# Norm chain of q and k folded from 32 partitions x 394 columns to 64 x 198, with norm and g matmuls in two halves and a new order of the steps

## The chip, the cores and the metric

One core of one Trainium2 chip runs the whole program; the metric is the device time of one execution in microseconds. Fewer is better. The kernel before took 2285.57 us (median of 3 runs, 2282.22 to 2286.5).

## The reference, cut to what matters

A small vision transformer on 64 images of 224x224: patch embedding, a class token, one attention block with 16 heads of 16 features, one feed-forward block with spiking neurons.

```
h = concat([cls, patches(x) @ W.T + b])                 # (64, 197, 256)
z = layernorm(h)
q, k, v = silu(z @ Wq.T), silu(z @ Wk.T), silu(z @ Wv.T)   # 16 heads of 16
r_q, r_k = norm(q, axis=-1), norm(k, axis=-1)
scores = (q / (r_q + 1e-6)) @ (k / (r_k + 1e-6)).T
scores = scores * (r_q * q_scale) * (r_k * k_scale).T    # causal mask, softmax
h = h + (softmax(scores) @ v) @ Wo.T
y = square(relu(layernorm(h) @ W_fc.T)) @ W_proj.T
out = h + (sum of the spikes of 5 steps driven by y) / 5
```

The part that the change touches is the factor r / (r + 1e-6) that each q and k vector is multiplied by. It is one number for each token, each head, and q or k: 2 x 16 x 394 numbers for a pair of images.

## The kernel before

The program works on 32 pairs of images. A pair has T2 = 2 x 197 = 394 tokens, and nearly all its data lie with features on the 128 partitions and the 394 tokens along the columns. Every pair goes through some 55 kinds of steps, each on one engine. The table `STEPS_AT` gives each step a place; 32 places (`SLOTS`) make one turn of a loop, and a step at place x is done in the turn that is `x // 32` turns away from its pair's own. So one turn holds work of about five pairs: the feed-forward steps of one, the second half of the attention of the next, the first half of the one after, the projections of q, k and v of a later one, the embedding of the last. Sorting all steps by their place inside the turn gives one list, and each engine (TensorE, VectorE, ScalarE, GpSimd, SyncE's DMA queue) issues its own steps in that order. Semaphores carry the real dependences; an engine that waits holds up everything behind it.

PSUM has eight banks in four families: D (3 banks, all the large matmuls), S (2, scores), T (2, transposed scores) and O (1, outputs). Within a family a planner (`bank_uses`) gives each use the bank that is free first by the places in the table. The first matmul of a use waits until the last reader of the use before it has freed the bank.

The chain of the norm, for a pair: `square` (ScalarE, line 633) writes q² and k² into `sq` (4 groups of 128 features x 394 tokens). `norm_mm` (TensorE, line 481) multiplies them with 0/1 matrices `hrows`, four matmuls that add up in one bank of D to 32 rows (16 heads for q, 16 for k) of 394 tokens. `norm_out` (ScalarE, line 637) copies the 32 rows into `th`. `over_norm` (GpSimd, lines 864 to 895) takes 11 instructions for the square root: a seed, two Newton rounds of four, two additions. `recip` is one RECIPROCAL on VectorE (line 773), `gate` one product on GpSimd (line 901) that writes `g_sb`. `g_mm` (TensorE, line 487) spreads `g_sb` back to 128 features with `hcols`, one matmul for each of the four groups c. `q_hat` (VectorE, line 778) reads it, multiplies `s2` and frees the bank. After that the values are split into three bfloat16 parts (`part0_q`, `rest_q`, `part1_q` on ScalarE and VectorE, `part2_q` on GpSimd, line 919), and `restack` (SyncE, lines 393 and 395) copies the parts in 12 DMAs into `qst` and `kst`. The first `score` matmul of a pair (line 498) waits until all 12 have landed. `load_x` (SyncE, line 382) fetches the patches of a later pair into `x_sb` once the embedding matmuls (line 423) have read the buffer; it stands in the same queue.

Other names below: `wo_mm` (line 562, output projection), `ffn1_mm` and `ffn2_mm` (571, 582), `v_mm` (473), `st` (519 to 523, transposed scores), `pv` (539 to 544), `ot_mm` (552), `smax` (792, 796, on VectorE, row maxima that free an S bank), `p2` (807, VectorE, frees a T bank), `rstd2` (GpSimd, 877 to 884, sixteen tiny instructions), `o_div` (GpSimd, 928), `o` (VectorE, 816 and 819), `spikes` (VectorE, 837 to 845).

`sq`, `hrows`, `hcols` and `g_sb` have the type fp32r. A matmul of two fp32 operands is recorded as two MATMULs; one of fp32r operands as one.

## Time and profile before

| | |
|---|---|
| profiled execution, time / span | 2285.05 / 2283.1 us |
| TensorE matmul busy | 2133.2 us, 93% |
| VectorE busy | 1787.6 us, 78% |
| ScalarE busy | 1468.9 us, 64% |
| GpSimd busy | 1109.3 us, 49% |
| mean granted TensorE clock | 0.973 |

The first table of a profile sums each engine's busy time over the span. A matmul's record lasts until its result is out, so matmuls that follow each other closely overlap in the record; the cost of one in a stream is the distance from its start to the next start. The granted clock is 1.00 from about 230 us to 1900 us, where all five stages of the turn are filled; the time of the kernel is made there.

### The profile page before, as it was taken

To read this page: it belongs to the slowest core of one execution; us is meant where nothing else is said; L and a number is where in the kernel's file an instruction comes from. 1 tells how busy PE (TensorE), PEld (TensorE's weight loads), DVE (VectorE), ACT (ScalarE), POOL (GpSimd) and SP (SyncE) were. 2 spreads that over 40 slices of the span, in tenths; PEclk is the share of its full clock that TensorE was granted. 3 is DMA by queue.
4 is the path that set the end of the run, shared out by engine and by line. 5 is a ranking of instruction groups with operands and counts; after the bars stand their busy time and mean duration, and the time that the engine had idled before them with its cause. 6 is when DMAs were issued, how large, how long until landed. Compare 5 with 4: busy or idle time off the path is not lost.

```text
span 2283.1 us, 52137 instructions
## 1 busy us (share of the span) xinstructions
PE 2133.2 (93%) x17024; PEld 1397.4 (61%) x17024; DVE 1787.6 (78%) x7228; ACT 1468.9 (64%) x4001; POOL 1109.3 (49%) x2372
## 2 busy tenths in 40 slices
PE   4689999999999999999999999999999999999886
PEld 2456666666666666666666666666666666666554
DVE  4477888878888887888887788888788888878863
ACT  2367666667666667766666776666776666677652
POOL 2344545455454555544555545454554545555421
PEclk7779999999999999999999999999999999999998
DMA  3222221122222112222112222211222221121100
GB/s 122 65 65 65 73 73 45 40 62 73 72 73 65 35 50 71 72 73 73 47 38 62 73 73 73 71 35 51 63 73 73 73 66 33 51 71 51 51 9 15
DMA packets 73468, 138.03 MB, mean 60 GB/s; under 512 B 14064, under 2 KB 64240, under 8 KB 68848
## 3 DMA queue, kind: packets, MB, share of 16 engines
q1 hardware_dynamic: 73200, 134.69, 20.0%
q8 instruction: 139, 2.28, 0.4%
q14 instruction: 129, 1.06, 0.2%
HBM read 43.07 MB, written 12.91 MB: 25 GB/s over the span
## 4 chain that ended last, share of the span: by engine, by line
PE 69%; DVE 16%; ACT 5%; DMA 4%; issue 3%; POOL 2%; SPq 0%; ACTq 0%; DVEq 0%
PE bankD L571 14%; PE bankD L582 10%; PE bankD L423 9%; PE bankD L465 8%; PE bankD L562 4%; DMA kst<-part 4%; DVE th L773 4%; DVE cn L840 3%; PE bankT L523 3%; PE bankD L473 3%; PE bankT L521 3%; PE bankS L500 3%; DVE p L807 2%; ACT bankT L694 2%; PE bankD L433 2%
## 5 line engine op out<-in xcount | busy, mean ns | idle before, releaser
L691 ACT ACTIVATE p<-bankT 128x266 f16<-128x266 f32 x1024 | 398.9, 390 | 462.2 <-PE bankT L523 342.9
L807 DVE TENSOR_TENSOR p<-bankT,p 128x266 f16<-128x266 f32 x1024 | 429.9, 428 | 143.5 <-ACT bankT L694 135.2
L796 DVE CUSTOM_DVE_ANT_0 bankS<-bankS,rowmask 128x197 f32<-128x197 f32 x1024 | 409.1, 400 | 0.0
L694 ACT ACTIVATE bankT<-bankT 128x266 f32<-128x266 f32 x1024 | 384.1, 384 | 0.0
L582 PE MATMUL bankD<-hs,wproj 128*128 128x394 f32 x1024 | 381.4, 500 | 0.0
L571 PE MATMUL bankD<-l2T,wfc 128*128 128x394 f32 x1024 | 379.2, 503 | 0.8 <-issue 0.8
L792 DVE CUSTOM_DVE_ANT_0 bankS<-bankS,rowmask 69x69 f32<-69x69 f32 x1024 | 236.7, 231 | 169.9 <-PE bankS L500 169.7
L934 POOL TENSOR_TENSOR hs<-rr 128x394 f32<-128x394 f32 x256 | 214.8, 844 | 250.8 <-ACT rr L707 250.0
L423 PE MATMUL bankD<-x_sb,wtok 128*128 128x392 f32 x768 | 289.6, 503 | 8.1 <-DMA btok<-b_tok 8.1
L523 PE MATMUL bankT<-keymask,eyeb 128*128 128x197 bf16 x1024 | 255.4, 252 | 0.0
L521 PE MATMUL bankT<-qst,kst 99*128 99x197 bf16 x1024 | 253.8, 250 | 0.0
L919 POOL TENSOR_TENSOR part<-th,part 128x394 bf16<-128x394 f32 x128 | 119.4, 943 | 272.1 <-ACT part L673 272.1
L500 PE MATMUL bankS<-kst,qst 96*128 96x197 bf16 x1024 | 242.7, 252 | 0.0
L571 PEld LDWEIGHTS bankD<-l2T,wfc 128*128 128x128 f32 x1024 | 180.9, 191 | 94.3 <-issue 2.3
L582 PEld LDWEIGHTS bankD<-hs,wproj 128*128 128x128 f32 x1024 | 180.1, 190 | 85.0
L498 PE MATMUL bankS<-kst,qst 96*128 96x69 bf16 x1024 | 195.5, 199 | 27.8 <-DMA kst<-part 14.4
L519 PE MATMUL bankT<-qst,kst 99*128 99x69 bf16 x1024 | 202.2, 197 | 15.1 <-DVE p L807 8.6
L539 PE MATMUL bankO<-vst,p 128*128 128x51 bf16 x1024 | 192.1, 190 | 15.7 <-DVE p L807 10.5
L465 PE MATMUL bankD<-lnT,wqk 128*128 128x394 f32 x512 | 199.0, 513 | 0.8 <-issue 0.8
L543 PE MATMUL bankO<-vst,p 69*128 69x51 bf16 x1024 | 189.8, 187 | 0.0
L542 PE MATMUL bankO<-vst,p 128*128 128x51 bf16 x1024 | 188.1, 185 | 0.0
L544 PE MATMUL bankO<-vst,p 69*128 69x51 bf16 x1024 | 188.0, 185 | 0.0
(109 smaller groups left out, 5551.5 us busy)
## 6 DMA issues: line engine op xcount, KB each, us to landing
qst<-part SPq DMA_DIRECT2D x192, 197.0 KB, 3.4
kst<-part SPq DMA_DIRECT2D x192, 197.0 KB, 3.1
x_sb<-x_t SPq DMA_DIRECT2D x32, 1176.0 KB, 5.7
out_t<-cn SPq DMA_DIRECT2D x32, 394.0 KB, 2.9
qst<-mp SPq DMA_DIRECT2D x192, 6.2 KB, 1.9
wfc<-w_fc SPq DMA_DIRECT2D x1, 1024.0 KB, 7.1
wproj<-w_proj SPq DMA_DIRECT2D x1, 1024.0 KB, 9.1
wtok<-w_tok SPq DMA_DIRECT2D x1, 768.0 KB, 4.2
```

The costliest lines, as they stand in the source:

```text
L423: mm = pe.matmul(psum_of("embed", m, p)[:, 0:2 * PATCHES], wtok[:, k, m * P:(m + 1) * P], x_sb[:, k, :], start=(k == 0), stop=(k == KC - 1))
L465: mm = pe.matmul(psum_of("qk", c, p)[:, 0:T2], wqk[:, k, c * P:(c + 1) * P], lnT[:, k, :], start=(k == 0), stop=(k == DC - 1))
L500: pe.matmul(s[:, TAIL:PCOLS], qst[b][0:KROWS, at, q0 + TAIL:q0 + TOK], kst[b][0:KROWS, k0:k0 + TOK], start=True, stop=True).then_inc(full_ ...
L521: pe.matmul(t[:, TAIL:PCOLS], kst[b][:, k0:k0 + P], qst[b][:, at, q0:q0 + TOK], start=False, stop=False, skip_group_check=True)
L523: pe.matmul(t[:, 0:TOK], eyeb[:, :], keymask[:, :], start=False, stop=True, skip_group_check=True).then_inc(full_of("st", n, p), 1)
L571: mm = pe.matmul(psum_of("ffn1", f, p)[:, 0:T2], wfc[:, k, f * P:(f + 1) * P], l2T[:, k, :], start=(k == 0), stop=(k == DC - 1))
L582: mm = pe.matmul(psum_of("ffn2", m, p)[:, 0:T2], wproj[:, f, m * P:(m + 1) * P], hs[:, f, :], start=(f == 0), stop=(f == FC - 1))
L691: act.activation(p1[:, n % 2, 0:PCOLS], psum_of("st", n, p)[:, 0:PCOLS], ACT.Exp)
L694: act.activation(psum_of("st", n, p)[:, 0:PCOLS], psum_of("st", n, p)[:, 0:PCOLS], ACT.Exp).then_inc(s_p1, 1)
L792: dve.tensor_tensor_reduce(out=head, in0=head, in1=rowmask[0:TAIL, 0:TAIL], scale=1.0, scalar=2 * NEG, op0=ALU.add, op1=ALU.max, accum_out ...
L796: dve.tensor_tensor_reduce(out=tail, in0=tail, in1=rowmask[:, TAIL:PCOLS], scale=1.0, scalar=2 * NEG, op0=ALU.add, op1=ALU.max, accum_out= ...
L807: dve.tensor_tensor(p2[:, n % 2, 0:PCOLS], psum_of("st", n, p)[:, 0:PCOLS], p1[:, n % 2, 0:PCOLS], ALU.subtract).then_inc(free_of("st", n, ...
```

## The change

The 394 tokens are folded: rows 0 to 31 of the chain hold columns 0 to 197, rows 32 to 63 columns 196 to 393 (two columns are computed twice). `hrows` picks 64 of its columns for each half and `norm_mm` becomes eight matmuls of 198 columns with 64 output rows that add up in one region. The 11 instructions of `over_norm`, `recip`, `gate` and `norm_out` work on 64 x 198 in place of 32 x 394. `g_mm` makes two matmuls for each c, of 198 and 196 columns, with 64 input rows; `hcols` grows to 64 x 4 x 256. The numbers in `STEPS_AT` are all new, so the order on every engine changes, and the D banks are given out anew. No step is added or dropped.

```diff
+QCOLS = 198
...
-        hcols = sb("hcols", [2 * HEADS, 4, P], F32R)
+        hcols = sb("hcols", [4 * HEADS, 4, 2 * P], F32R)
...
-        r2, nwr, rinv = (th[0:2 * HEADS, j, :] for j in range(3))
-        g_sb = sb("g_sb", [2 * HEADS, T2], F32R)
+        r2, nwr, rinv = (th[0:4 * HEADS, j, 0:QCOLS] for j in range(3))
+        g_sb = sb("g_sb", [4 * HEADS, QCOLS], F32R)
...
             def norm(p, b, k):
                 pe.wait_ge(s_sq, 4 * (p + 1))
                 wait_free(pe, "norm", 0, p)
-                for c in range(4):
-                    mm = pe.matmul(psum_of("norm", 0, p)[:, 0:T2], hrows[:, c, :], sq[:, c, :], start=(c == 0), stop=(c == 3))
+                for j, x0 in ((0, 0), (1, T2 - QCOLS)):
+                    for c in range(4):
+                        mm = pe.matmul(psum_of("norm", 0, p)[0:4 * HEADS, 0:QCOLS], hrows[:, c, 4 * HEADS * j:4 * HEADS * (j + 1)],
+                                       sq[:, c, x0:x0 + QCOLS], start=(j == 0 and c == 0), stop=(j == 1 and c == 3))
...
-                pe.matmul(psum_of("g", c, p)[:, 0:T2], hcols[:, c, :], g_sb[:, :], start=True,
-                          stop=True).then_inc(full_of("g", c, p), 1)
+                for j, x0, x1, at in ((0, 0, QCOLS, 0), (1, QCOLS, T2, 2 * QCOLS - T2)):
+                    mm = pe.matmul(psum_of("g", c, p)[:, x0:x1], hcols[:, c, P * j:P * (j + 1)], g_sb[:, at:QCOLS], start=True, stop=True)
+                mm.then_inc(full_of("g", c, p), 1)
...
-    "part2_q": (-3.764, -2.159, 4.501, 5.216),
+    "part2_q": (-3.609, 1.173, 2.905, 5.333),
```

Three places of the order matter below. Line numbers of the new kernel are 1 higher for SyncE and 4 higher for most of GpSimd and TensorE.

SyncE's queue, one turn in the steady part, the kernel before: the last parts of one pair are stacked, and the patches of a later pair are loaded between them.

```order
L395 DMA qst1<-part1 16x8x788 x2
L393 DMA kst1<-part1 16x8x788 x2
L395 DMA qst1<-part2 16x8x788
L382 DMA x_sb<-x_t 128x2352
L393 DMA kst1<-part2 16x8x788
L400 DMA qst0<-mp 1x16x197 x3
```

The same queue and place in the changed kernel:

```order
L396 DMA qst1<-part1 16x8x788 x2
L394 DMA kst1<-part1 16x8x788 x2
L396 DMA qst1<-part2 16x8x788
L394 DMA kst1<-part2 16x8x788
L383 DMA x_sb<-x_t 128x2352
L401 DMA qst0<-mp 1x16x197 x3
```

The load of the patches has moved behind the last stacking DMA.

TensorE around the second half of `g_mm`, the kernel before (L487 is `g_mm`, L498 `score`, L552 `ot_mm`, L473 `v_mm`, L562 `wo_mm`, L539 the first matmul of a `pv`):

```order
L487 MATMUL bankD0<-g_sb,hcols 128x394
L487 MATMUL bankD2<-g_sb,hcols 128x394
...
L552 MATMUL bankD0<-eyef,ot 128x128
...
L473 MATMUL bankD2<-wv,lnT 69x256 x2
L498 MATMUL bankS0<-kst0,qst0 128x69
...
L487 MATMUL bankD0<-g_sb,hcols 128x394
L539 MATMUL bankO0<-vst0,p1 128x51
...
L562 MATMUL bankD0<-oT,wo 128x394 x2
```

The changed kernel (L491 is `g_mm`, L586 `ffn2_mm`, L556 `ot_mm`, L474 `v_mm`, L566 `wo_mm`):

```order
L491 MATMUL bankD0<-g_sb,hcols 128x198
L491 MATMUL bankD0<-g_sb,hcols 128x196
...
L491 MATMUL bankD2<-g_sb,hcols 128x198
L491 MATMUL bankD2<-g_sb,hcols 128x196
L586 MATMUL bankD1<-hs,wproj 128x394 x2
...
L556 MATMUL bankD0<-eyef,ot 128x128
...
L474 MATMUL bankD2<-wv,lnT 69x256 x2
...
L491 MATMUL bankD0<-g_sb,hcols 128x198
L491 MATMUL bankD0<-g_sb,hcols 128x196
...
L566 MATMUL bankD0<-oT,wo 128x394 x2
```

An `ffn2_mm` quarter now stands between the third `g_mm` and the `ot_mm` that needs the bank of the second; the last `g_mm` and the first `wo_mm` share a bank as closely as before.

GpSimd from the end of the norm chain on, the kernel before (L895 ends `over_norm`, L901 is `gate`, L919 `part2_q`, L877 starts `rstd2`):

```order
L895 TENSOR_SCALAR th<-th 32x394 x2
L913 TENSOR_TENSOR vst0<-tv,vst0 69x16x16
L928 TENSOR_TENSOR ot<-o17,rd 128x2x64 x2
L901 TENSOR_TENSOR g_sb<-th 32x394
L928 TENSOR_TENSOR ot<-o17,rd 128x2x64
L919 TENSOR_TENSOR part2<-th,part1 128x394
L928 TENSOR_TENSOR ot<-o17,rd 128x2x64
L919 TENSOR_TENSOR part2<-th,part1 128x394
L906 TENSOR_TENSOR tv<-v2,vst1 128x256
L877 TENSOR_SCALAR nw2<-mv2 128x4
```

The changed kernel (L899, L905, L923 and L881 in their places):

```order
L899 TENSOR_SCALAR th<-th 64x198 x2
L917 TENSOR_TENSOR vst0<-tv,vst0 69x16x16
L932 TENSOR_TENSOR ot<-o17,rd 128x2x64
L905 TENSOR_TENSOR g_sb<-th 64x198
L932 TENSOR_TENSOR ot<-o17,rd 128x2x64 x2
L923 TENSOR_TENSOR part2<-th,part1 128x394
L910 TENSOR_TENSOR tv<-v2,vst1 128x256
L881 TENSOR_SCALAR nw2<-mv2 128x4
```

One `o_div` has moved behind the gate, and the second `part2_q` of the pair behind `rstd2`.

## Rows read from the trace of the kernel before

**Rows 1.** The head of the page: span and TensorE's busy time.

```profile
span 2283.1 us, 52137 instructions
...
PE 2133.2 (93%) x17024; PEld 1397.4 (61%) x17024; DVE 1787.6 (78%) x7228; ACT 1468.9 (64%) x4001; POOL 1109.3 (49%) x2372
```

**Rows 2.** The one RECIPROCAL of each pair: durations, first and last start.

```profile
L773 DVE RECIPROCAL th<-th x32: 2593/2594/2605, 50.9 to 2119.0; 32x394 f32<-32x394 f32 x32
```

**Rows 3.** Busy time of the engines by stretch: the steady part, then 15 us of one turn.

```profile
core 0: us, PE busy (x) PEld busy (x) DVE busy (x) ACT busy (x) POOL busy (x), PEclk, DMA share, GB/s
233.80:1901.50 1667.70, 1619.61 (x13182) 1064.49 (x13181) 1370.07 (x5577) 1132.59 (x3100) 854.58 (x1836) 1.00 0.21 63
975.00:980.00 5.00, 5.00 (x43) 3.50 (x42) 5.00 (x11) 2.13 (x6) 1.57 (x5) 1.00 0.00 0
980.00:985.00 5.00, 4.44 (x35) 2.61 (x34) 4.72 (x18) 1.72 (x5) 1.14 (x2) 1.00 0.00 0
985.00:990.00 5.00, 4.31 (x23) 2.49 (x22) 5.00 (x19) 3.30 (x9) 0.94 (x1) 1.00 0.11 25
```

**Rows 4.** What TensorE waited for, 233.8 to 1901.5 us: total us, times, longest.

```profile
PE bankD L562 <- DVE th L778: 17.2, 25, 0.7
PE bankD L487 <- POOL g_sb L901: 10.6, 25, 0.7
PE bankS L498 <- DMA kst<-part: 6.2, 8, 1.6
PE bankT L519 <- DVE p L807: 4.4, 25, 0.2
PE bankS L498 <- DVE mx L796: 4.3, 24, 0.2
```

**Rows 5.** Costs by line and shape: count, then busy us, mean ns, idle before.

```profile
L773 DVE RECIPROCAL th<-th 32x394 f32<-32x394 f32 x32 | 83.0, 2594 | 16.0 <-POOL th L895 16.0
L869 POOL TENSOR_TENSOR th<-th 32x394 f32<-32x394 f32 x64 | 55.9, 873 | 5.0
L819 DVE RECIPROCAL rd<-o 128x8 f32<-128x8 f32 x256 | 52.1, 203 | 8.8
L871 POOL TENSOR_SCALAR nw<-nw 128x4 f32<-128x4 f32 x192 | 37.3, 194 | 16.8
L923 POOL TENSOR_TENSOR mp<-mr,mp 16x197 bf16<-16x197 f32 x64 | 33.6, 525 | 170.1 <-ACT mp L684 170.1
L871 POOL TENSOR_SCALAR th<-th 32x394 f32<-32x394 f32 x64 | 33.2, 519 | 2.9
```

**Rows 6.** One pair's norm chain in time: start us, us, engine, line.

```profile
966.13 0.52 POOL L864 TENSOR_SCALAR th<-th 32x394 int32<-32x394 int32 x1
...
973.97 1.12 POOL L895 TENSOR_SCALAR th<-th 32x394 f32<-32x394 f32 x2
...
979.91 0.87 POOL L901 TENSOR_TENSOR g_sb<-th 32x394 fp32r<-32x394 f32 x1 [3.35 <-DVE th L773]
```

**Rows 7.** TensorE in time: `norm_mm`, `g_mm`, each with what follows, and `ffn1_mm`.

```profile
963.72 0.96 PE L481 MATMUL bankD<-sq,hrows 128*128 128x394 f32 x4
...
964.52 0.21 PE L498 MATMUL bankS<-kst,qst 96*128 96x69 bf16 x1
...
983.14 0.62 PE L487 MATMUL bankD<-g_sb,hcols 32*128 32x394 f32 x2
...
983.69 0.21 PE L498 MATMUL bankS<-kst,qst 96*128 96x69 bf16 x1
...
1007.57 2.84 PE L571 MATMUL bankD<-l2T,wfc 128*128 128x394 f32 x8
```

**Rows 8.** The weight loads of the same two `g_mm`, in time.

```profile
983.14 0.29 PEld L487 LDWEIGHTS bankD<-g_sb,hcols 32*128 32x128 f32 x2 [0.16 <-issue]
```

**Rows 9.** The chain that ended last, in time: the load, then the last stacking DMA.

```profile
1004.03 0.33 SPq L382
...
1004.41 6.84 DMA kst<-part
```

**Rows 10.** TensorE's longest wait in the first 100 us.

```profile
PE bankD L487 <- POOL g_sb L901: 12.0, 1, 12.0
```

More of the change, by code:

```diff
@@ L110 @@
-    "silu_qk": (-19.816, -19.663, -18.405, -17.392),
-    "square": (-20.064, -18.760, -17.130, -16.870),
-    "norm_mm": (-16.652,),
-    "norm_out": (-15.797,),
-    "over_norm": (-16.291, -15.198, -14.966, -14.957, -14.873, -14.236, -13.978, -11.360, -11.319, -11.224,
-        -10.945),
-    "recip": (-10.787,),
-    "gate": (-4.150,),
-    "g_mm": (-9.005, -8.217, -8.002, -6.192),
-    "q_hat": (-8.590, -7.689, -7.434, -5.912),
-    "part0_q": (-8.092, -5.805, -2.468, -1.612),
-    "rest_q": (-6.103, -2.792, -2.434, -1.953),
@@ L176 @@
-    "spikes": (83.631, 83.938, 84.435, 84.712, 85.101, 87.673, 89.572, 89.768, 90.119, 90.308, 90.524, 92.252),
-    "store": (107.645,),
+    "load_x": (-54.187,),
+    "embed_mm": (-35.450, -34.044, -33.379, -32.563, -31.318, -30.827),
+    "embed_out": (-31.565, -29.747),
+    "turn1_mm": (-29.260, -28.531),
+    "turn1_out": (-28.957, -28.399),
+    "stats1": (-27.704, -27.623),
+    "rstd1": (-25.803,),
+    "apply1": (-24.233, -24.060, -23.742, -23.681),
+    "back1_mm": (-23.300, -22.841),
@@ new lines @@
+    "back1_out": (-23.146, -22.073),
+    "qk_mm": (-21.877, -21.320, -20.366, -18.819),
+    "tanh_qk": (-21.296, -20.968, -20.449, -18.219),
+    "silu_qk": (-20.804, -19.031, -18.500, -18.220),
+    "square": (-20.482, -20.052, -17.901, -17.669),
+    "norm_mm": (-16.897,),
+    "norm_out": (-15.771,),
+    "over_norm": (-16.670, -14.254, -13.871, -13.128, -13.025, -11.856, -11.630, -9.203, -9.102, -9.094,
+        -8.745),
+    "recip": (-10.964,),
+    "gate": (-7.155,),
+    "g_mm": (-9.354, -9.246, -8.531, -7.237),
@@ new lines @@
+    "q_hat": (-9.041, -8.062, -7.511, -6.321),
+    "part0_q": (-8.768, -7.646, -2.769, -2.465),
+    "rest_q": (-6.406, -3.595, -2.107, -0.607),
+    "part1_q": (-4.236, -2.066, 0.413, 0.875),
+    "part2_q": (-3.609, 1.173, 2.905, 5.333),
+    "restack": (-5.188, -0.573, -0.468, -0.234, 0.315, 0.630, 2.162, 2.739, 5.123, 5.381, 8.259, 8.979),
+    "v_mm": (-10.382, -7.520, -4.338, -1.792),
+    "tanh_v": (-10.415, -5.455, -1.889, -1.301),
+    "silu_v": (-9.079, -5.707, -0.370, 0.341),
+    "part0_v": (-9.589, -1.024, 5.369, 6.538),
@@ new lines @@
+    "max_mm": (16.673, 34.393),
+    "max1": (16.688, 34.923),
+    "max_rest": (16.509, 34.728),
+    "max2": (17.810, 35.489),
+    "max3": (19.726, 37.520),
+    "max_rows": (22.104, 49.652),
[3 rows of a table added]
+    "exp": (21.288, 22.437, 24.391, 25.523, 26.833, 28.888, 29.569, 31.036, 31.701, 32.730, 34.289, 34.615,
[12 rows of a table added]
+    "o_div": (28.165, 36.575, 41.448, 47.128, 47.373, 49.266, 56.661, 58.097),
+    "ot_mm": (52.938, 55.877),
+    "ot_out": (54.321, 57.102),
+    "wo_mm": (58.263, 59.487),
+    "residual": (59.546, 59.769),
@@ new lines @@
+    "turn2_mm": (60.303, 61.287),
+    "turn2_out": (60.642, 61.252),
+    "stats2": (60.869, 61.714),
+    "rstd2": (63.623,),
+    "apply2": (65.624, 65.700, 65.739, 66.028),
+    "back2_mm": (66.195, 66.511),
+    "back2_out": (66.995, 67.000),
+    "ffn1_mm": (67.766, 68.199, 69.984, 70.842, 71.850, 72.516, 76.243, 78.408),
+    "relu": (69.976, 71.581, 72.127, 72.271, 72.576, 74.815, 77.744, 80.260),
+    "square_relu": (71.242, 71.447, 71.839, 73.296, 74.711, 75.434, 76.394, 79.251),
+    "ffn2_mm": (79.749, 81.135, 82.111, 82.400, 84.693, 84.878, 85.873, 87.498),
@@ L968 @@
     head_rows = np.zeros((P, 4, P), f)
-    head_cols = np.zeros((2 * HEADS, 4, P), f)
+    head_cols = np.zeros((4 * HEADS, 4, 2 * P), f)
     for c in range(4):
-        head_rows[feature, c, 8 * c + feature % 8] = 1
-        head_cols[8 * c + feature % 8, c, feature] = 1
+        for j in range(2):
+            head_rows[feature, c, 6 * HEADS * j + 8 * c + feature % 8] = 1
+        for j in range(2):
+            head_cols[2 * HEADS * j + 8 * c + feature % 8, c, P * j + feature] = 1
     def per_feature(s):
```

65 lines of the change are left out of this document (13 added, 52 removed), and 30 rows, old and new, of the table STEPS_AT.

## The prediction

> **What bounds the kernel now.** I read the head of the page first, then the stretches, then the waits of TensorE, and only then the instructions of the chain. The page shows TensorE's matmuls busy for 93% of the span, far above the other engines [rows 1]. One turn of the loop takes (2119.0 - 50.9) / 31 = 66.7 us by the starts of the RECIPROCAL, of which there is one for each pair [rows 2]. In the steady part, 25 turns long, TensorE is busy 1619.6 of 1667.7 us at a granted clock of 1.00 (2.4 GHz), so it is idle for 48.1 us, 1.9 us a turn [rows 3]. TensorE is the bound. A change that leaves its work as it is can win those 1.9 us a turn and no more of the steady part: 1.9 x 31 = 60 us at the very best. What an engine saves off TensorE's path is worth nothing by itself.
>
> The waits name 42.7 of the 48.1 us [rows 4]. The largest is `wo_mm` waiting for `q_hat` on VectorE, 17.2 us or 0.69 a turn. Next is `g_mm` waiting for `gate`, that is, for the end of the very chain that is changed: 10.6 us, 0.42 a turn. The first `score` of a pair waits 6.2 us in all for the last stacking DMA, 0.25 a turn. Two hand-overs of S and T banks cost 0.18 and 0.17 a turn. In the 15 us around the end of the chain VectorE is busy 14.72 of 15 us, and TensorE loses 1.25 us there [rows 3]: in this stretch VectorE is the second bound, and the RECIPROCAL lies in it.
>
> **The chain gets shorter.** On GpSimd the cost goes with the columns. A TENSOR_TENSOR takes 873 ns on 32x394 and 525 ns on 16x197 [rows 5]; I take 530 ns for 64x198, since the rows give no sign of a price for partitions. A TENSOR_SCALAR takes 519 ns on 394 columns and 194 on 4 [rows 5], so (519 - 194) / 390 = 0.83 ns a column and 355 ns at 198. `over_norm` is six of the first and five of the second kind: 6 x 0.87 + 5 x 0.52 = 7.8 us before, 6 x 0.53 + 5 x 0.355 = 5.0 us after, 2.8 us less; the gate saves 0.34. If partitions did cost, the bound from above is that nothing is saved. The RECIPROCAL takes 2594 ns on 394 columns and 203 on 8 [rows 5], so 6.2 ns a column and about 1.38 us at 198: 1.2 us less, on VectorE where it is full. `norm_out` saves at most some 0.2. In all 4.5 us of a chain that today runs from 966.13 to 980.78, with 0.87 for the gate at its end [rows 6].
>
> **What that is worth.** `g_mm` waits 0.42 us a turn, at most 0.7 [rows 4]. A chain 4.5 us shorter, with the RECIPROCAL still at about the same place in VectorE's order, ends well ahead: over_norm is done earlier and the RECIPROCAL takes half. I count the whole wait as gone: -0.42. Behind `g_mm` the same `q_hat` frees the bank of the same `wo_mm`: the last `g_mm` and the first `wo_mm` share bank D0 in both orders, with only one or two short `pv` between. The `q_hat` cannot start before that matmul ends, so the 0.69 stays in the main: 0. In the order, `ot_mm` for the second image no longer follows its bank's `g_mm` closely, but the third `g_mm` needs the bank of the first, and the `ffn2_mm` quarter that stood between them has moved behind both: 4 matmuls at (2.84 - 0.50) / 7 = 0.334 us, 1.3 us less cover [rows 7]. Before it can run, the first `g_mm` has to end and its `q_hat` to be done, so a wait of a few tenths can come up there.
>
> **The DMA queue.** In the chain that ended last the load of the patches is issued at 1004.03, the last stacking DMA only then, at 1004.41, and it takes 6.84 us to land [rows 9], beside the load. Putting the load behind it frees it of both. Against this, the second `part2_q` now stands behind `rstd2` on GpSimd, so three of them (about 0.9 us each, an estimate from the 873 ns of the product on as many columns [rows 5]) follow it in place of two. One later by about 1 us, and at least 3 us faster to land: the 0.25 goes. The load is not missed before the next turn's embedding.
>
> **TensorE's own work.** Four `norm_mm` take 0.80 us from the first to the next matmul, 963.72 to 964.52; two `g_mm` take 0.55, 983.14 to 983.69, so four take 1.10 [rows 7]. Together 1.90 us a turn. The columns to be streamed stay the same (1584 for 1576, and 1576 for 1576), but in 16 pieces in place of 8. No row shows an fp32r matmul of 198 columns. From below: nothing more than now, 1.90. The loads of 128 columns of weights follow each other at 0.29 - 0.18 = 0.11 us [rows 8], against 0.80 / 8 = 0.10 us for half of a `norm_mm` [rows 7]. If the loads set the pace in `g_mm`, eight pieces cost 8 x 0.01 = 0.1 more, and I take that: +0.1. From above: an fp32 call is two passes of 0.334 us on 394 columns [rows 7], 0.336 us for 198; 16 of these are 5.4 us, +3.5 a turn. I take the low end, since `norm_mm` now goes at 0.2 us for 394 columns, one pass, and nothing but the length changes.
>
> The Trainium skill, "TensorE: Matmul & The Clock Gate", section "LDWEIGHTS (loading the stationary operand)", says that a load costs its columns at 1.2 GHz and not its rows, 107 ns for 128 columns. The trace agrees with 0.11. By that rule going from 32 to 64 input rows in `g_mm` is free, `norm_mm`'s loads of 64 columns are halved, and `g_mm`'s loads outlast the matmuls of a half; its section "Back-to-back issue gap" adds that both together set the spacing. By these a half of `g_mm` cannot be faster than its 107 ns load, eight of them 0.86 us and not less than today's 1.10, so they would give 0 in place of my +0.1, 3 us less in all.
>
> **The sum.** A turn: -0.42 (gate) -0.25 (DMA) -0.18 (one of the two hand-overs, as the table deals all of them anew) +0.10 (halves) +0.20 for new waits, such as the third `g_mm` on its bank, gives -0.55; times 31 turns -17 us. At the start nothing covers the chain: TensorE waits 12.0 us for the first gate [rows 10], and 4.5 of them go; 0.5 come back for the larger `hcols`. So -17 - 4 = -21 us against the profiled execution's own 2285.05 us, which is half a microsecond under the median of the runs: **2264 us**, 0.9% less.
>
> **The rivals.**
> *The wait of wo_mm goes too.* VectorE is full from 975 to 980 and from 985 to 990 [rows 3]; if the 0.69 is its queue rather than the latency of the pair `g_mm` to `q_hat`, 1.2 us less work ahead of it takes the wait away: 0.69 x 31 = 21 more, 2243 us. Against it: the bank is handed over just as closely.
> *The waits only move.* The table deals out all places anew; if new waits eat what goes, the start alone is won: 2281 us. For it: TensorE's work has not shrunk. Against: two of the waits have a cause that is taken away.
> *The weight loads lie open.* On the other side, one mechanism at `norm_mm` and `g_mm`: if the load of each short matmul is not hidden behind the one before, a piece costs 0.11 + 0.10 = 0.21 us, 16 pieces 3.4 us in place of 1.9, +1.5 a turn, +45: 2309 us. It decides from 21 / 31 = 0.7 us a turn on. For it: before the two `g_mm` the load stood alone, with 0.16 us idle ahead [rows 8]. Against: the second load began 0.11 us after the first, under its matmul.
> *Short fp32r matmuls go at the pace of fp32.* 16 pieces at 0.336 us, +3.5 a turn, 107 in all: 2371 us. For it: only that no short one is in the trace. Against: 394 columns go in one pass.
> *The stacking comes too late.* With one more `part2_q` behind `rstd2`, the last part is about 1 us later; if its DMA takes 6.84 us all the same, `score` waits 1 us more a turn than today's 0.25 and gives the gain back: about 2290.
>
> **How the numbers follow.** Chances: the forecast 0.50 (its own range 2245 to 2280), `wo_mm` too 0.13, waits only move 0.12, loads lie open 0.10, fp32's pace 0.12, stacking late 0.03. The range leaves out the 0.12 and a little at the low end, and reaches to the open loads: 2238 to 2310. This kernel's runs can tell about 0.2%, 4.6 us, from no change. Faster: 0.50 + 0.13 and a part of the third, 0.67; within 0.2%: 0.09; slower: 0.24.
>
> **What would show it.** In the profile after: RECIPROCAL near 1.38 us; GpSimd's products on 64x198 near 0.53; TensorE's wait for the gate near zero in the steady part, that of `wo_mm` still about 0.7; the last stacking DMA ahead of the load and landing in 3 to 4 us, with no wait of `score` for it; eight `norm_mm` in about 0.8 us, two halves of a `g_mm` in about 0.3; the turn at 66.2 us. I am wrong if the halves of `norm_mm` start more than 0.13 us apart, or if TensorE's idle time a turn is not below 1.5 us.

## The result, and the profile after

The changed kernel takes **2213.0 us** (median of 4 runs, 2211.22 to 2213.68) against 2285.24 us (4 runs, 2282.22 to 2286.5): ratio 0.9685, 95% interval 0.9668 to 0.9701, 72 us less. The forecast was 21 us less, and 2213 lies below its range of 2238 to 2310. The profiled execution has a span of 2211.3 us.

The head of the page after, which answers to [rows 1], and the chain that ended last, by engine:

```profile
span 2211.3 us, 52649 instructions
...
PE 2110.7 (95%) x17280; PEld 1435.7 (65%) x17280; DVE 1735.3 (78%) x7228; ACT 1456.2 (66%) x4001; POOL 1032.0 (47%) x2372
...
PE 88%; DVE 5%; ACT 2%; issue 1%; DMA 1%; POOL 1%; SPq 0%; ACTq 0%; DVEq 0%
```

The RECIPROCAL of each pair (durations; first and last start), the steady part by the windows view (it begins and ends as [rows 3] does), and what TensorE waited for in it (total us, times, longest). They answer to [rows 2], [rows 3] and [rows 4]:

```profile
L777 DVE RECIPROCAL th<-th x32: 1370/1374/1384, 49.7 to 2048.9; 64x198 f32<-64x198 f32 x32
```

```profile
225.00:1840.00 1615.00, 1596.09 (x13356) 1092.90 (x13355) 1325.08 (x5574) 1124.06 (x3101) 798.16 (x1832) 1.00 0.22 65
```

```profile
PE bankD L566 <- DVE th L782: 12.5, 25, 0.6
PE bankS L502 <- DVE mx L800: 3.1, 19, 0.2
PE bankT L523 <- DMA qst<-mp: 2.1, 2, 1.9
```

A turn takes (2048.9 - 49.7) / 31 = 64.49 us, against 66.71: 2.22 less. This mean, which the prediction uses too, takes in the first two turns, which are shorter since the stages of the turn are still being filled. The third RECIPROCAL parts them from the rest; first the kernel before, then the changed one:

```profile
L773 DVE RECIPROCAL th<-th x1: 2593/2593/2593, 167.5 to 167.5; 32x394 f32<-32x394 f32 x1
```

```profile
L777 DVE RECIPROCAL th<-th x1: 1384/1384/1384, 156.6 to 156.6; 64x198 f32<-64x198 f32 x1
```

The 29 later turns take (2119.0 - 167.5) / 29 = 67.29 us each before and (2048.9 - 156.6) / 29 = 65.25 after, **2.04 less**, 59 us in all. Of the other 13 us, 1.2 lie ahead of the first RECIPROCAL and 9.8 in the first two turns (116.6 us before, 106.9 after), the rest at the end. In the first 170 us TensorE's wait for the first gate is 7.4 us in place of the 12.0 of [rows 10], and its waits for stacking DMAs (`kst<-part`) are 0.9 us in place of 8.2. The wait for the gate is gone from the steady part, and so are the DMA `kst<-part` and the hand-over of the T banks. The wait of `wo_mm` is still there, 12.5 / 25 = 0.50 us a turn in place of 0.69.

**A puzzle shows at once.** TensorE's idle time is 48.1 of 1667.7 us before, 1.94 for a turn of 67.29, and (1615.00 - 1596.09) = 18.9 of 1615 after, 0.76 a turn. It fell by 1.18, while the turn fell by 2.04: 0.9 us a turn came from somewhere the idle column does not show. Where not said otherwise, a turn length below is the mean of all 31, from the first and last RECIPROCAL.

The prices of the chain, by line and shape (busy us, mean ns, idle before), which answer to [rows 5]; L905 is the gate's product:

```profile
L777 DVE RECIPROCAL th<-th 64x198 f32<-64x198 f32 x32 | 44.0, 1374 | 10.3 <-POOL th L899 10.3
L873 POOL TENSOR_TENSOR th<-th 64x198 f32<-64x198 f32 x64 | 33.8, 528 | 5.0
L899 POOL TENSOR_SCALAR th<-th 64x198 f32<-64x198 f32 x64 | 22.8, 356 | 5.4
L905 POOL TENSOR_TENSOR g_sb<-th 64x198 fp32r<-64x198 f32 x32 | 22.8, 713 | 73.7 <-DVE th L777 73.7
```

The end of one pair's chain in time, first on GpSimd (answers to [rows 6]), then on TensorE (to [rows 7]); columns are start us, us, engine, line:

```profile
1002.19 0.80 POOL L899 TENSOR_SCALAR th<-th 64x198 f32<-64x198 f32 x2
...
1006.54 0.73 POOL L905 TENSOR_TENSOR g_sb<-th 64x198 fp32r<-64x198 f32 x1 [2.45 <-DVE th L777]
```

```profile
1008.08 0.44 PE L491 MATMUL bankD<-g_sb,hcols 64*128 64x198 f32 x2
1008.45 0.21 PE L502 MATMUL bankS<-kst,qst 96*128 96x69 bf16 x1
...
1057.35 0.96 PE L483 MATMUL bankD<-sq,hrows 128*64 128x198 f32 x8
1058.16 0.21 PE L502 MATMUL bankS<-kst,qst 96*128 96x69 bf16 x1
```

And the RECIPROCAL between them on VectorE, with the end of the instruction ahead of it:

```profile
1004.61 0.55 DVE L844 SCALAR_TENSOR_TENSOR cn<-bankD,cn 128x394 f32<-128x394 f32 x1
1005.09 1.37 DVE L777 RECIPROCAL th<-th 64x198 f32<-64x198 f32 x1
```

Two distances matter later. GpSimd's part ends at 1002.99 and VectorE comes to the RECIPROCAL at 1005.09, so `over_norm` is **2.1 us early**. The gate ends at 1007.27 and `g_mm` starts at 1008.08, so the gate is **0.81 us early**. Eight `norm_mm` take 0.81 us (1057.35 to 1058.16), where four took 0.80. The two halves of one `g_mm` take 0.37 up to the next matmul of another step; in the kernel before, a single `g_mm` followed by `pv` took 0.38 (1053.76 to 1054.14).

### The profile page after: what moved, and what is told of

Its sections match the earlier page's. It is cut to its first block, busy times and chain, and to the rows that moved or that the text cites. A ratio compares the mean times of both kernels' runs of the same rounds, so it can differ in the third digit from the quotient of the medians.

```text
span 2211.3 us, 52649 instructions
## 1 busy us (share of the span) xinstructions
PE 2110.7 (95%) x17280; PEld 1435.7 (65%) x17280; DVE 1735.3 (78%) x7228; ACT 1456.2 (66%) x4001; POOL 1032.0 (47%) x2372
## 4 chain that ended last, share of the span: by engine, by line
PE 88%; DVE 5%; ACT 2%; issue 1%; DMA 1%; POOL 1%; SPq 0%; ACTq 0%; DVEq 0%
PE bankD L586 16%; PE bankD L575 13%; PE bankD L424 12%; PE bankD L466 8%; PE bankD L474 5%; PE bankD L566 4%; PE bankT L527 4%; PE bankT L525 4%; PE bankS L504 4%; PE bankD L491 2%; PE bankD L434 2%; PE bankD L456 2%; PE bankS L502 2%; PE bankT L523 2%; PE bankO L543 1%; DVE p L811 1%
## 5 line engine op out<-in xcount | busy, mean ns | idle before, releaser
L575 PE MATMUL bankD<-l2T,wfc 128*128 128x394 f32 x1024 | 383.8, 503 | 1.0 <-issue 0.6
L586 PE MATMUL bankD<-hs,wproj 128*128 128x394 f32 x1024 | 382.2, 503 | 0.0
L932 POOL TENSOR_TENSOR ot<-o,rd 128x128 f32<-128x128 f32 x256 | 109.9, 434 | 412.0 <-DVE rd L823 409.4
L424 PE MATMUL bankD<-x_sb,wtok 128*128 128x392 f32 x768 | 283.5, 500 | 8.7 <-DMA btok<-b_tok 8.7
L504 PE MATMUL bankS<-kst,qst 96*128 96x197 bf16 x1024 | 241.1, 252 | 0.0
L586 PEld LDWEIGHTS bankD<-hs,wproj 128*128 128x128 f32 x1024 | 180.2, 190 | 88.3
L523 PE MATMUL bankT<-qst,kst 99*128 99x69 bf16 x1024 | 201.5, 197 | 12.0 <-DVE p L811 6.1
L424 PEld LDWEIGHTS bankD<-x_sb,wtok 128*128 128x128 f32 x768 | 138.3, 193 | 77.8 <-DMA btok<-b_tok 8.7
L547 PE MATMUL bankO<-vst,p 69*128 69x51 bf16 x1024 | 187.7, 187 | 0.0
```

The costliest lines, as they stand in the source:

```text
L424: mm = pe.matmul(psum_of("embed", m, p)[:, 0:2 * PATCHES], wtok[:, k, m * P:(m + 1) * P], x_sb[:, k, :], start=(k == 0), stop=(k == KC - 1))
L504: pe.matmul(s[:, TAIL:PCOLS], qst[b][0:KROWS, at, q0 + TAIL:q0 + TOK], kst[b][0:KROWS, k0:k0 + TOK], start=True, stop=True).then_inc(full_ ...
L523: pe.matmul(t[:, 0:TAIL], kst[b][:, k0 + P:k0 + 2 * P], qst[b][:, at, q0 + P:q0 + TOK], start=True, stop=False, skip_group_check=True)
L575: mm = pe.matmul(psum_of("ffn1", f, p)[:, 0:T2], wfc[:, k, f * P:(f + 1) * P], l2T[:, k, :], start=(k == 0), stop=(k == DC - 1))
L586: mm = pe.matmul(psum_of("ffn2", m, p)[:, 0:T2], wproj[:, f, m * P:(m + 1) * P], hs[:, f, :], start=(f == 0), stop=(f == FC - 1))
```

## The experiments

Each kernel is the one before or the changed one with a single edit, and is called by the first two characters of its label (a1, c4). Turns are in us, each read from one profiled execution; "more" and "less" are against the kernel that was edited. The changed kernel, profiled a second time, gave 64.49 again. The kernel before scatters more: its runs beside the experiments lie between 2280 and 2295 us, which is 0.5 us a turn, so of its turn differences the second decimal says little.

### The two halves of the change

The changed kernel with the old table (a1, the fold alone), and the kernel before with the new table (a2, the order alone; it is the same edit the other way round):

```diff
 changed kernel
-STEPS_AT = {new table}
+STEPS_AT = {old table}
```

> The changed kernel with the old table of places: folded chain, halved matmuls, old order. Theory 'order' (most of the 72 us comes from the new table, because it takes waits out of TensorE's row that have nothing to do with the norm chain): the fold alone removes the wait for the gate, 0.58 us a turn by the distance of starts, and some 4 us at the start, so about 2285 - 18 - 4 = 2263 us, turn 66.1 us. Theory 'fold' (the shorter chain and 1.2 us less on VectorE carry it): 2235 us or less.

> The kernel before with the new table of places: chain on 32 x 394, whole matmuls, new order. Theory 'order': the waits for S, T and D banks and for the last stacking DMA stay away, only a wait for the gate comes up again, up to 1 us a turn: 2225 to 2245 us. Theory 'fold': most of the gain is lost, 2260 us or more.

The fold alone: 2261.37 us, ratio 0.9879 (0.9861 to 0.9898), turn 65.94, **0.77 less**, as the theory 'order' had it. The order alone: 2318.64 us, ratio 1.0122 (1.0101 to 1.0143), turn 67.81, **1.10 more**. So the two do not add up: on top of the fold the same order gives 65.94 - 64.49 = **1.45 less**. With the first two turns apart:

| | first two turns together, us | mean of the 29 later | median of these |
|---|---|---|---|
| kernel before | 116.6 | 67.29 | 67.05 |
| fold alone (a1) | 110.0 | 66.69 | 66.65 |
| order alone (a2) | 113.0 | 68.59 | 68.39 |
| both (changed kernel) | 106.9 | 65.25 | 65.08 |

In the first two turns the two edits do add up. In the later ones the fold alone gives 0.60, the order alone costs 1.30, and the order on top of the fold gives 1.44. What TensorE waited for with the order alone, and its windows around one gate wait (the column behind POOL is the granted clock, as a share of 2.4 GHz):

```profile
PE bankD L487 <- POOL g_sb L901: 41.5, 24, 1.7
PE bankD L562 <- DVE th L778: 11.9, 24, 0.5
```

```profile
993.00:995.00 2.00, 0.31 (x1) 0.00 (x0) 1.97 (x5) 0.45 (x2) 1.08 (x1) 1.00 0.00 0
995.00:997.00 2.00, 1.95 (x15) 1.11 (x16) 2.00 (x11) 0.78 (x3) 0.40 (x1) 1.00 0.00 0
997.00:998.00 1.00, 1.00 (x2) 0.49 (x3) 0.77 (x4) 0.86 (x3) 0.00 (x0) 0.58 0.00 0
998.00:999.00 1.00, 1.00 (x3) 0.49 (x2) 0.74 (x2) 0.62 (x1) 0.00 (x0) 0.50 0.00 0
999.00:1000.00 1.00, 1.00 (x7) 0.59 (x6) 0.31 (x1) 0.00 (x0) 0.00 (x0) 0.50 0.00 0
```

The new order asks for the gate earlier. With the long chain, TensorE then waits 1.7 us each turn, and on VectorE the RECIPROCAL itself waits for GpSimd 19.9 us in all, 0.83 a turn. After the wait the granted clock falls to 0.50 (1.2 GHz) for about 3 us; four `ffn2_mm` take 2.73 us there in place of 1.49. Neither theory had that price. Over the whole steady part the clock is 0.97 in this run:

```profile
225.00:1840.00 1615.00, 1555.28 (x12498) 1044.77 (x12496) 1293.24 (x5282) 1066.52 (x2928) 842.74 (x1739) 0.97 0.21 60
```

An estimate from this row: 0.03 x 1615 us is about 2 us a turn for the clock. The gate wait is 1.7 in place of 0.4, another 1.3. Together 3.3, while the order costs 1.3 in the later turns, so it wins about 2 us elsewhere even here. The old order was laid around the long chain, and the new one can only be used with the short one.

### What the RECIPROCAL's columns are worth

```diff
 changed kernel (a3: all 394 columns; c4: 290)
-                dve.reciprocal(r2, rinv).then_inc(s_rec, 1)
+                dve.reciprocal(th[0:4 * HEADS, 0, 0:290], th[0:4 * HEADS, 2, 0:290]).then_inc(s_rec, 1)
 kernel before (c5)
-                dve.reciprocal(r2, rinv).then_inc(s_rec, 1)
+                dve.reciprocal(th[0:2 * HEADS, 0, 0:198], th[0:2 * HEADS, 2, 0:198]).then_inc(s_rec, 1)
```

> The changed kernel with the RECIPROCAL over all 394 columns of the 64 rows (the 196 columns more are not used; the result is unchanged), so 1.2 us more on VectorE per pair and in the chain, nothing else. If the relief of VectorE in its full stretch matters, 0.3 to 1.2 us a turn come back: 2222 to 2250 us. If the gain is a matter of the order, the gate still comes in time: 2213 to 2218 us.

> The changed kernel with RECIPROCAL over 290 columns in place of 198, 0.57 us more on VectorE in each turn and nothing else. With 394 columns it had cost 0.97 us a turn, with 1.2 us more on VectorE, and part of that was time at a lower granted clock. Theory 1 (VectorE's time in this place is TensorE's time one for one): about 0.5 us a turn, 2228 to 2231. Theory 2 (there is slack first, and the cost begins behind it): 2213 to 2218. Theory 3 (the new gate wait lowers the clock as in that run): above 2231 and windows with a granted clock below 1.

> The kernel before with RECIPROCAL over the first 198 of its 394 columns; the reciprocals of the other 196 columns are left out, so the output is not the reference's. VectorE has 1.2 us less in each turn, GpSimd's chain and TensorE's order are as before. Theory (of the 0.77 us a turn that the fold gave in the old order, VectorE's relief is all): 2261 and the gate wait gone or nearly. Rival (GpSimd's part of the chain behind the reciprocal gives its share): 2270 to 2280, with a gate wait of some tenths left.

With 394 columns, 1.22 us more on VectorE: 2242.24 us, turn 65.46, 0.97 more. With 290 columns, 0.57 us more: 2212.86 us, turn 64.51, **no change**. The 0.81 us by which the gate is early explains both. In the run with 290 columns the gate and the `g_mm` stand like this, 1009.42 to 1009.65, so 0.23 are left of the 0.81:

```profile
1008.69 0.73 POOL L905 TENSOR_TENSOR g_sb<-th 64x198 fp32r<-64x198 f32 x1 [2.99 <-DVE th L777]
```

```profile
1009.65 0.43 PE L491 MATMUL bankD<-g_sb,hcols 64*128 64x198 f32 x2
```

With 394 columns the gate wait is back (row below; 0.47 a turn, near 1.22 - 0.81 = 0.41), and behind five of these 25 waits the clock falls to 0.50 again, some 3 us each time. At half speed this is some 7.5 us, 0.3 a turn (an estimate), so wait and clock together make up most of the 0.97.

```profile
PE bankD L491 <- POOL g_sb L905: 11.7, 25, 0.5
```

In the kernel before, RECIPROCAL over 198 columns gives 2271.51 us, ratio 0.992 (0.9891 to 0.9949), turn 66.28, **0.43 less**, and the gate wait is gone from its waits. That is one step of the prediction by itself: -0.42 for the gate wait. The fold gave 0.77, so 0.34 a turn or 10.6 us in all are left for GpSimd's part and the halves. The turns say where: 4.5 of them lie in the first two, which take 114.5 us here and 110.0 with the fold. GpSimd's shorter part counts there: the first `g_mm` starts at 54.47 here, as in the kernel before, and at 51.94 with the fold. The other 6 us lie in the later turns (mean 66.91 here, 66.69 with the fold), and there in the few long ones, since the median is 66.60 here and 66.65 with the fold. In a turn of median length VectorE's relief is all that the fold gives.

### How long GpSimd's chain may be

Eight `tensor_scalar` that nobody reads, among the steps of `over_norm` (b1: 64 x 128, 293 ns each; c1: 64 x 394, 520 ns each):

```diff
 changed kernel
+                if 1 <= j < 9:
+                    if 8 * p + j > 1:
+                        pool.wait_ge(s_dm, 8 * p + j - 1)
+                    pool.tensor_scalar(th[0:4 * HEADS, 3, :], th[0:4 * HEADS, 3, :], 1.0, 0.0, ALU.mult, ALU.add).then_inc(s_dm, 1)
```

> The changed kernel with eight filler instructions of GpSimd (64x128, about 0.30 us and 0.09 us between them, results unchanged) among over_norm, so the GpSimd part of the chain is 3.1 us longer, about what the fold saved there; VectorE and TensorE have the same work. In the changed kernel the chain's end on GpSimd is 2.1 us ahead of the RECIPROCAL. Theory 'VectorE must not be held up' (a RECIPROCAL that comes to the head of VectorE's queue before its data is ready stops a full engine): 3.1 - 2.1 = 1.0 us a turn comes back, 2235 to 2250 us, with a wait of VectorE for GpSimd ahead of the RECIPROCAL. Rival (the GpSimd part was never near the path): 2213 to 2218 us.

> The changed kernel with eight more tensor_scalar instructions a pair in GpSimd's norm chain, now over 64 partitions by 394 columns (about 0.52 us each by the row of such an operation of 394 columns, against 0.29 in the run before it); gaps between the chain's dependent instructions can hide about 0.1 us of each, so the reciprocal's input comes about 3.4 us later. In the changed kernel it stood ready 2.1 us before VectorE came to the reciprocal. Theory (the chain's length costs only what exceeds that slack): VectorE waits for GpSimd about 1.3 us a turn and the time is 2235 to 2260. Rival (the gate product behind the reciprocal has slack of its own, so that nothing is late for TensorE): 2213 to 2220 with a VectorE wait in the rows that no TensorE wait answers to.

The short fillers cost nothing: 2214.34 us, turn 64.41. On GpSimd the idle time ahead of the gate's product fell from 2.45 to 1.04, so the chain ended about 1.4 us later, inside the 2.1. That is less than the eight fillers' 2.3 us. The next rows say why: successive instructions stand 0.48, 0.26, 0.51 and 0.26 us apart, where in the changed kernel a TENSOR_TENSOR of 0.53 us stood 0.61 us before the instruction that reads it.

```profile
1001.92 0.51 POOL L871 TENSOR_TENSOR th<-th 64x198 f32<-64x198 f32 x1
1002.40 0.29 POOL L898 TENSOR_SCALAR th<-th 64x128 f32<-64x128 f32 x1
1002.66 0.52 POOL L873 TENSOR_TENSOR th<-th 64x198 f32<-64x198 f32 x1
1003.17 0.29 POOL L898 TENSOR_SCALAR th<-th 64x128 f32<-64x128 f32 x1
1003.43 0.35 POOL L875 TENSOR_SCALAR th<-th 64x198 f32<-64x198 f32 x1
```

The long fillers use up the 2.1 us: 2252.66 us, ratio 0.9837 (0.9809 to 0.9865), turn 65.66, **1.17 more**. The wait of the RECIPROCAL, 29.0 / 25 = 1.16 a turn, where 1.3 was expected, is the same size:

```profile
DVE th L777 <- POOL th L903: 29.0, 25, 1.2
```

TensorE's gate wait accounts for 0.49 of it (12.2 us, 20 times) and a DMA wait for 0.26. The rest is not named in its wait rows; behind five of the gate waits the granted clock is at 0.50 for some 3 us, which by the same estimate as above is 0.3 a turn. With these runs the slack of each link is measured: `over_norm` has 2.1 us, the gate 0.8.

### The load of the patches

```diff
 changed kernel (a4)
-    "load_x": (-54.187,),
+    "load_x": (-55.500,),
 kernel before (b2), and the fold with the old table (d1)
-    "load_x": (-61.364,),
+    "load_x": (-57.000,),
```

> The changed kernel with one place moved: the load of the patches stands before the last stacking DMA again. If the DMA hand-over was worth more than the 0.25 us a turn that the waits showed, 8 to 25 us come back: 2221 to 2238 us, with the last stacking DMA at 6 to 7 us and a wait of the first score for it. Rival: the other waits had set the pace before, and the last stacking is in time anyway: 2213 to 2216 us.

> The kernel before with one place moved: the load of the patches stands behind the last stacking DMA. Putting it back in the changed kernel cost 0.84 us a turn. If the queue place is worth the same here: about 2260 us. If only what the waits showed (0.25 us a turn, 0.3 with the hidden part): 2274 to 2278 us. If other waits had set the pace: 2282 to 2287 us.

> The changed kernel with the old order, and of the new order one number alone: load_x at -57.000 in place of -61.364, so that the load of the patches is issued behind the last stacking DMA, as in the changed kernel. The fold with the old order had taken 65.94 us a turn, the changed kernel 64.49. Theory 1 (of the order's 1.45 the load's place is what putting it back in the new order cost, 0.84): 65.1 us a turn, about 2235. Theory 2 (it is what it gave in the kernel before, 0.54, or no more than the DMA wait of 0.25 by its rows with what these hide; the rest are the hand-overs of banks that the order parts): 65.4 to 65.7 a turn, 2244 to 2254.

Put ahead of the last stacking DMA in the changed kernel, the load costs 0.84 a turn (2243.12 us, turn 65.33). Put behind it in the kernel before, it gives **0.54** (2271.6 us, ratio 0.9934, 0.992 to 0.9949, turn 66.17); with the fold and the old order it gives 0.28 (2251.03 us, turn 65.66). The prediction had 0.25. TensorE's first waits in the changed kernel with the load put back, then in the kernel before with the load moved:

```profile
PE bankS L502 <- DMA kst<-part: 14.1, 18, 2.5
PE bankD L566 <- DVE th L782: 12.5, 25, 0.6
```

```profile
PE bankD L562 <- DVE th L778: 17.2, 25, 0.7
PE bankD L487 <- POOL g_sb L901: 10.3, 24, 0.7
```

The wait is uneven, 18 times up to 2.5 us, so it is nothing that an average over turns bounds. The same edit is worth three different sums in three surroundings; by the medians of the runs, divided by 31, they are 0.97, 0.42 and 0.33, in the same order of size. So the load's share of the order's 1.45 depends on where one starts: added to the old order it is 0.28, which leaves 1.17 for the rest of the table; taken out of the new order it is 0.84, which leaves 0.61.

### Cover for the hand-overs of banks

Six edits of one or two numbers move a step so that more or less of other work lies ahead of a matmul that needs a bank back:

```diff
 b3, kernel before: -    "ffn2_mm": (80.705, 81.718,   +    "ffn2_mm": (80.705, 81.370,
 b4, changed:       -    "wo_mm": (58.263,             +    "wo_mm": (59.400,
 c3, changed:       -    "ffn1_mm": (..., 69.984,      +    "ffn1_mm": (..., 70.080,
 d4, changed:       -    "ffn2_mm": (79.749, 81.135,   +    "ffn2_mm": (79.749, 81.300,
 d7, changed:       -    "g_mm": (..., -7.237)         +    "g_mm": (..., -7.530)
                    -    "q_hat": (..., -6.321)        +    "q_hat": (..., -6.620)
 c2, changed:       -    "tanh_v": (-10.415, -5.455,   +    "tanh_v": (-10.415, -6.700,
                    -    "silu_v": (-9.079, -5.707,    +    "silu_v": (-9.079, -6.350,
```

> The kernel before with one quarter of ffn2_mm moved ahead of score 17, as in the new table, which puts 1.34 us of matmuls between st 26 and st 28 on one T bank and between the score hand-overs around 17. By the distances of starts these two hand-overs cost 0.34 and 0.40 us a turn, twice what the wait rows show. The T wait goes; the S wait moves to score 18. Theory 'hidden waits count in full': 0.3 to 0.5 us a turn, 2269 to 2276 us. Rival 'the wait rows are the cost' (0.18): 2279 to 2281 us.

> The changed kernel with the first wo_mm moved behind a pv, a score, a pv and an st, so its D bank has 0.65 us more cover after the last g_mm. Its wait for q_hat is 0.49 us in the rows and 0.64 us by the distances of starts. If the wait is simply covered: 0.5 to 0.64 us a turn less, 2193 to 2198 us. If it moves to turn2_mm, which now follows wo_mm and its residual more closely: 2205 to 2213 us.

> The changed kernel with one number of the order moved: the third ffn1_mm group of a turn stands one place later (69.984 becomes 70.080), between the second score step and the group behind it, so that the score step that takes over a bank from a score has 1.3 us more work ahead of it. Theory (a hand-over of a bank costs TensorE the distance that cover doesn't fill, here 0.3 us a turn by the distance of starts, and cover placed elsewhere takes it away): about 2203. Rival (as in the two earlier moves of cover, the wait moves to where the cover was taken from): 2213 to 2222, with a new wait in the rows.

> The changed kernel with one number of the order: the second ffn2_mm group of a turn stands behind the next score and st step in place of ahead of them, as in the kernel before. There, these two hand-overs cost TensorE 0.40 and 0.34 us by the distance of starts, and nothing of it in the changed kernel. Theory (the order's gain is made of such hand-overs that now have work ahead of them): 0.5 to 0.7 us a turn more, 2228 to 2235, with waits for L800 and L811 of about 0.18 each a turn in the rows. Rival (a wait that is taken up here is missing at the next hand-over, as cover moved in the kernel before gave nothing): 2212 to 2219.

> The changed kernel with the fourth g_mm ahead of the second v_mm (-7.237 becomes -7.530) and its q_hat two places earlier on VectorE (-6.321 becomes -6.620). The second v_mm, 0.87 us, then lies between the g_mm and the wo_mm that takes over its bank, whose wait is the largest left, 0.49 a turn by its rows and 0.64 by the distance of starts. Theory (that wait is the closeness of the two and can be covered without taking cover from another): 0.3 to 0.5 us a turn less, 2197 to 2204. Rival (cover is a zero sum, the v_mm now waits for ot_out in its bank or the pv for its p): 2211 to 2220 with a new wait in the rows.

> The changed kernel with tanh_v and silu_v of the second v_mm earlier (-5.455 becomes -6.700, -5.707 becomes -6.350), so that wo_mm takes over the bank of that v_mm and not that of the last g_mm. Theory (the wait of wo_mm is for its bank's reader; a bank that is read earlier makes it shorter): 0.2 to 0.5 us a turn less, 2197 to 2207. Rival (the q_hat that is now behind silu_v, or the other engines' places, make another wait): 2211 to 2222.

**Moved, not gained.** b3 gave nothing: 2293.76 us, ratio 1.0034 (1.0019 to 1.0049), turn 66.78. The two waits of 4.3 and 4.4 us [rows 4] came up larger elsewhere, 8.3 and 6.4 us. b4 took away the wait of `wo_mm` and was slower: 2229.04 us, turn 64.96, 0.47 more. Its one wait now:

```profile
PE bankO L543 <- DVE p L811: 27.6, 25, 1.2
```

The `wo_mm` had been the work that covered the next `pv`. c3 changed nothing: 2213.75 us, turn 64.54, the same rows.

**Undone.** d4 puts `ffn2_mm` behind the score and st steps, as the order before had it: 2238.18 us, ratio 0.9788 (0.977 to 0.9806), turn 65.32, **0.83 more**. The place in time on TensorE:

```profile
1072.17 0.21 PE L502 MATMUL bankS<-kst,qst 96*128 96x69 bf16 x1
1072.21 0.25 PE L504 MATMUL bankS<-kst,qst 96*128 96x197 bf16 x1
1073.05 0.21 PE L523 MATMUL bankT<-qst,kst 99*128 99x69 bf16 x1 [0.58 <-DVE p L811]
...
1073.27 1.18 PE L586 MATMUL bankD<-hs,wproj 128*128 128x394 f32 x3
```

Where nothing waits, the next matmul starts 0.09 us behind a row such as L504. Here it starts 0.84 behind, so it is 0.75 late by its start, and the row shows 0.58. That is most of the 0.83. The kernel before lost 0.34 and 0.40 by the distance of starts at the two hand-overs of this place, so d4 does not price the gain exactly. It does show the mechanism: a hand-over with `ffn2_mm` ahead of it costs nothing, and without it up to 0.8. That the rest of the table's gain is made of such places is likely, but not shown.

**Gained.** d7 puts the fourth `g_mm` ahead of a `v_mm` and its `q_hat` two places earlier: 2206.02 us (2204.35 to 2206.94), ratio 0.9646 (0.9628 to 0.9663). c2 lets `wo_mm` take over another bank: 2205.8 us, ratio 0.9645 (0.9628 to 0.9663). In both the wait of `wo_mm` for `q_hat`, which the prediction held to be fixed, is gone; smaller ones stand in its place, first d7's, then c2's:

```profile
PE bankD L474 <- ACT oT L703: 6.7, 25, 0.3
```

```profile
PE bankD L566 <- DVE v L771: 7.6, 25, 0.5
```

To compare them on one chip, the last two runs are the changed kernel again, and d7 with that `v_mm` one step later (-7.520 becomes -7.370):

> The changed kernel itself, word for word, once more beside the run after it. Both theories: 2211 to 2216, as before; it makes the comparison with the next kernel one of the same chip and time.

> The changed kernel with the fourth g_mm and its q_hat earlier as in d7_g_mm_earlier, and also the second v_mm behind the score that followed it (-7.520 becomes -7.370), since in d7_g_mm_earlier that v_mm waits 0.27 us a turn for ot_out in its bank and the score does not. Theory (0.12 us more work ahead of that v_mm is 0.1 us less wait): about 2203, 0.4% less than the changed kernel. Rival (the wait of wo_mm comes back, as one step less lies ahead of it): 2206 or more.

The changed kernel again: 2213.98 us (2210.94 to 2214.41), turn 64.49. The last one: 2205.95 us (2202.31 to 2206.98), ratio to the kernel before 0.9643 (0.9628 to 0.9659), turn 64.25. The two sets of runs do not overlap: 8 us or 0.36% less. It is no better than d7 or c2: all three are faster than the changed kernel by about as much, and none that was tried is faster. The steady part of the two (first the changed kernel again):

```profile
225.00:1840.00 1615.00, 1597.25 (x13373) 1093.65 (x13371) 1325.59 (x5580) 1125.74 (x3104) 799.58 (x1832) 1.00 0.22 65
```

```profile
225.00:1840.00 1615.00, 1609.24 (x13438) 1096.04 (x13437) 1331.71 (x5601) 1128.97 (x3117) 801.65 (x1840) 1.00 0.22 65
```

Here the puzzle stands the other way round: idle time fell from 0.71 to 0.23 a turn, by 0.48, and the turn by 0.24 only. The idle column is no measure of a turn in either direction.

## Why the prediction was wrong

**The step that failed** is the term for the new order. The sum has "-0.18 (one of the two hand-overs, as the table deals all of them anew)" and "+0.20 for new waits", together nothing. Measured on top of the fold, the order gives 1.45 us a turn, and 0.61 to 1.17 of this are beside the place of the load. That alone is 19 to 36 of the 51 us by which the forecast was short.

**The bound behind it failed too:** "A change that leaves its work as it is can win those 1.9 us a turn and no more of the steady part", 60 us at best. The later turns lost 2.04 each, 59 us in all. That this looks like the bound is chance: 0.76 of the idle time is still there, so only 1.18 of the 2.04 came out of it. The idle column counts time in which no matmul's record is open, and a record lasts until the result is out. Rows of the kernel before show what that hides, at one hand-over pair and at an `ot_mm`:

```profile
1102.33 0.27 PE L509 MATMUL bankS<-eyef,mx 128*16 128x128 f32 x1
1102.78 0.21 PE L498 MATMUL bankS<-kst,qst 96*128 96x69 bf16 x1 [0.18 <-DVE mx L796]
1102.82 0.25 PE L500 MATMUL bankS<-kst,qst 96*128 96x197 bf16 x1
1103.25 0.21 PE L519 MATMUL bankT<-qst,kst 99*128 99x69 bf16 x1 [0.18 <-DVE p L807]
...
1051.85 0.25 PE L523 MATMUL bankT<-keymask,eyeb 128*128 128x197 bf16 x1
1052.24 0.36 PE L552 MATMUL bankD<-eyef,ot 128*128 128x128 f32 x2
```

A matmul of 197 columns, such as L500 or L523, has the next one start 0.09 us behind it where nothing waits. The L519 starts 0.43 behind, so it is 0.34 late, and the row says 0.18. The L552 starts 0.39 behind, 0.30 late, and the row says nothing. Taken so, by distances of starts against the undisturbed distance of each shape, one turn of before holds about 4.4 us of lateness and one of after about 2.5. That 1.9 less is near the 2.04. Summed over 24 turns of each trace, with lateness under 0.05 us left out, it is 3.8 and 2.0. This is an account by rows and not an experiment, but it says that the idle time was no ceiling: before the change it was about half of what TensorE lost.

**The terms of the sum**, each against what was measured:
- *Gate, -0.42.* Right, in size too: the wait is gone, and 1.2 us less VectorE work alone gave 0.43 (c5), 0.38 in the later turns.
- *DMA, -0.25.* The mechanism was right: the last stacking DMA of the turn around 1031 us lands in 3.1 us, against 6.8 before and 5.9 in a4. The size was not: 0.54 in the kernel before, 0.28 with the fold, 0.84 in the new order.
- *Hand-overs, -0.18, and new waits, +0.20.* The largest miss, as said above. I took the table as something that deals places anew and gains nothing on the whole. It gave 1.17 beside the load (d1 against the changed kernel), or 0.61 if the load is taken out last (a4), and one place left without cover costs 0.83 (d4). The new wait of the third `g_mm` on its bank did not come.
- *Halves, +0.10.* About nothing: `norm_mm` 0.81 for 0.80; one `g_mm` up to the next other matmul 0.37 to 0.40. The Trainium skill, "TensorE: Matmul & The Clock Gate", section "LDWEIGHTS (loading the stationary operand)", prices a load by its columns and not its rows, by which 64 input rows in place of 32 are free. The trace agrees: the weight loads of `g_mm` have a mean record of 197 ns on 64 rows and 193 on 32.
- *Start, -4.* Right for what it named, the first gate wait (12.0 to 7.4 us), and too small for the start as a whole. Up to the third RECIPROCAL 11 us are gone, 7.7 of them with the fold alone. The waits for the stacking DMAs there, 8.2 us before and 0.9 after, were not in the sum. Nor was it noticed that the 66.7 us of a turn were a mean with two short ones in it; the stretch of [rows 3] is 24.8 turns, not 25.

The fold's share of a steady turn was about right: gate and halves make -0.32, and the fold alone gave 0.60 in the mean of the later turns and 0.40 in their median. What it gave beside this lies at the start, where nothing covers the chain. So of the steady turn it is the order, and not the fold, that the forecast missed.

The two signs that I had named for being wrong did not show: the halves of `norm_mm` start 0.10 us apart, below 0.13, and the idle time is 0.76, below 1.5. Neither asked whether the order gives more than forecast.

**"What an engine saves off TensorE's path is worth nothing by itself"** held inside the slacks (0.57 us more on VectorE, about 1.4 us more on GpSimd: nothing) and failed as a rule for this change. The short chain let the order ask for the gate earlier. With the long chain that order costs 1.10 a turn, with the short one it wins 1.45. I costed the two edits as a sum, and in the steady part they are one.

**`wo_mm` keeps its 0.69** was right for the kernel as it came (0.50, and the same pair of instructions), but wrong as a floor: d7 and c2 took that wait away.

**The chain's prices** held: RECIPROCAL 1.374 against 1.38, TENSOR_TENSOR 0.528 against 0.530, TENSOR_SCALAR 0.356 against 0.355. Only the gate's product takes 0.713 where 0.53 was taken. In [rows 5] and [rows 6] it cost as much as any other product on 394 columns, so nothing showed this, and no run tells its cause.

**The rivals.** Weight loads that lie open and fp32's pace are excluded by the distances above, 0.81 for eight `norm_mm`. That `wo_mm`'s wait goes too came to 0.19 of 0.69. "The waits only move" is what b3, b4 and c3 did, but not the table as a whole. No rival had an order that gains, and so none reached 2213.

What stays open: how the table's gain beside the load (0.61 to 1.17) is divided over its places, of which d4 touched one, and why the later turns with the fold have fewer long ones among them than those of c5. Larger mixtures of the two tables were not tried.
